# Weight staging through six buffers and three issuing engines instead of three buffers and two

### What does this kernel compute?

```python
xn = layernorm(x)                                  # x: (16, 2048, 1024)
q, k = xn @ W_q.T, xn @ W_k.T                      # 8 heads of 64
v = xn @ W_v.T
b = (q * k).sum(-1) / 8                            # per head
a = -softplus(xn @ W_alpha_w.T + W_alpha_b).sum(-1)
# per head: state_t = exp(a_t) * state_(t-1) + exp(b_t) * v_t, with its normalizer; y_t sums the heads
s = y @ W_o.T
gate = softmax(xn @ router_w.T + router_b).astype(bfloat16)
f = xn @ base_w.T + base_b + 2 * lora(xn @ lora_A, gate, lora_B)
out = x + s * silu(f)
```

### Which lines change?

The staging buffers go from three (`bsc`, `xb2`, `stg3`) to six (`stg4` to `stg6` are new tiles of 4 KB a partition). The streams go from three, two of them issued by ACT and one by GpSimd, to six, two each on ACT, SP and GpSimd. The casts alternate strictly between ACT and DVE, where two of three were ACT's. The small loads (`drb`, `dwab`, `dlb`, `dbb`) stay as they were, on `wf0` and `wf1` issued by ACT.

```diff
         sb("bsc", [128, D], F32)
-        sb("stg3", [128, D], F32)
+        for i in range(3, 7):
+            sb(f"stg{i}", [128, D], F32)
...
             widx = 0
-            stgs = ["bsc", "xb2", "stg3"]
-            streams = ["dma:wf0@act", "dma:wf1@act", "dma:wf2@pool"]
-            cast_eng = ["act", "dve", "act"]
+            stgs = ["bsc", "xb2", "stg3", "stg4", "stg5", "stg6"]
+            streams = ["dma:wf0@act", "dma:wf1@sp", "dma:wf2@pool",
+                       "dma:wf3@act", "dma:wf4@sp", "dma:wf5@pool"]
+            cast_eng = ["act", "dve", "act", "dve", "act", "dve"]
...
                 for k0 in range(0, KCH, step):
-                    stg = T[stgs[widx % 3]]
-                    E(streams[widx % 3],
+                    stg = T[stgs[widx % 6]]
+                    E(streams[widx % 6],
...
-                    if cast_eng[widx % 3] == "act":
+                    if cast_eng[widx % 6] == "act":
...
             def prep_w16(dw, dname):
                 nonlocal widx
-                stg = T[stgs[widx % 3]]
-                E(streams[widx % 3],
+                stg = T[stgs[widx % 6]]
+                E(streams[widx % 6],
```

### What did one profiled run look like?

One profiled execution on the slowest core, in us unless ns is written; L12 is line 12 of the kernel. 1 busy time (PEld: TensorE's weight loads), 2 busy tenths in 40 slices (PEclk: granted clock), 3 DMA queues, 4 the chain that ended last, 5 costly groups with the idle time before them and its releaser, 6 DMA issues.

```text
span 1399.9 us, 13867 instructions; the slowest of 8 cores (1389.4 to 1399.9 us)
## 1 busy us (share of the span) xinstructions
PE 962.2 (69%) x4000; PEld 393.7 (28%) x4000; DVE 529.7 (38%) x1203; ACT 440.5 (31%) x826; POOL 117.0 (8%) x136
## 2 busy tenths in 40 slices
PE   0310677777777777778777777878777777878775
PEld 0100233333232233333332333333332233333322
DVE  1011333343443433344433443344443443444443
ACT  1222223333323223333333233333333333333332
POOL 3000000000000000000000000000000000000000
PEclk9755578788787778887777778777777778777787
DMA  2646000000000000000000000000000000000000
GB/s 76 167 142 180 30 31 31 29 18 31 31 16 30 31 31 31 31 16 31 30 17 30 31 31 31 31 18 29 31 29 18 31 31 31 31 18 29 31 16 16
DMA packets 17296, 53.92 MB, mean 39 GB/s; under 512 B 3044, under 2 KB 3300, under 8 KB 17222
## 3 DMA queue, kind: packets, MB, share of 16 engines
q1 hardware_dynamic: 9792, 33.82, 7.0%
q10 hardware_dynamic: 5702, 12.92, 3.2%
q0 software_dynamic: 1728, 6.29, 1.6%
HBM read 36.12 MB, written 16.91 MB: 38 GB/s over the span
## 4 chain that ended last, share of the span: by engine, by line
PE 28%; DVE 22%; issue 16%; ACT 15%; DMA 14%; POOL 2%; DVEq 1%; ACTq 1%; POOLq 0%; SPq 0%
PE pv L589 8%; PE pq L672 5%; DVE wstf L687 4%; PE pk L672 4%; DMA selc<-pzs 3%; PE pal L743 3%; DMA pzs<-pzt 3%; ACT L764 3%; PE pw L743 2%; ACT bsc L764 2%; ACT xnt_h L465 2%; DVE ncsf L752 2%; DVE bsc L678 2%; DVE bsc L766 2%; ACT xnf L477 2%
## 5 line engine op out<-in xcount | busy, mean ns | idle before, releaser
L772 POOL TENSOR_TENSOR xb<-bsc,xb 128x1024 f32<-128x1024 f32 x32 | 76.4, 2389 | 764.9 <-DVE bsc L769 764.9
L426 PE MATMUL pv<-wv_h,xnt_h 128*128 128x512 bf16 x512 | 118.7, 386 | 19.3 <-ACT wv_h L338 19.3
L743 PE MATMUL pal<-wo_h,yt_h 128*128 128x512 bf16 x256 | 115.5, 603 | 18.0 <-ACT yt_h L730 13.2
L589 PE MATMUL pv<-wb_h,xnt_h 128*128 128x512 bf16 x512 | 118.3, 385 | 0.0
L672 PE MATMUL pq<-selc,bmptp 9*128 9x512 f32 x64 | 65.3, 1121 | 64.0 <-DMA selc<-pzs 64.0
L511 PE MATMUL pq<-wq_h,xnt_h 128*128 128x512 bf16 x256 | 67.2, 385 | 46.0 <-DVE wq_h L343 28.8
L678 DVE TENSOR_TENSOR bsc<-pq,m0r 128x512 f32<-128x512 f32 x32 | 22.1, 691 | 196.8 <-PE pq L672 196.8
L743 PE MATMUL pw<-wo_h,yt_h 128*128 128x512 bf16 x256 | 78.9, 437 | 4.8
L541 ACT ACT_TABLE_LOAD x31 | 39.8, 1283 | 127.7 <-DVE nmx L538 127.7
L766 DVE TENSOR_TENSOR bsc<-bsc,pal 128x512 f32<-128x512 f32 x32 | 22.0, 687 | 145.0 <-ACT bsc L764 145.0
L426 PEld LDWEIGHTS pv<-wv_h,xnt_h 128*128 128x128 bf16 x512 | 48.1, 99 | 81.8 <-issue 30.4
(11 more groups left out here) (154 smaller groups left out, 1369.3 us busy)
## 6 DMA issues: line engine op xcount, KB each, us to landing
xb<-x SPq DMA_DIRECT2D x32, 512.0 KB, 3.4
out<-xb SPq DMA_DIRECT2D x32, 512.0 KB, 2.7
stg<-wv POOLq DMA_DIRECT2D x3, 512.0 KB, 4.8
xb<-wv ACTq DMA_DIRECT2D x3, 512.0 KB
bsc<-wb ACTq DMA_DIRECT2D x3, 512.0 KB, 3.5
xb<-wb ACTq DMA_DIRECT2D x3, 512.0 KB
stg<-wo POOLq DMA_DIRECT2D x3, 512.0 KB, 4.8
bsc<-wo ACTq DMA_DIRECT2D x3, 512.0 KB, 3.7
```

What stands on the lines that cost most here:

```text
L426: last = e.matmul(dest_ap, xnth(k), wh[:, co:co + nblk], start=(k == 0), stop=(k == KCH - 1 and extra is None))
L589: last = e.matmul(dst, xnth(k), T["wb_h"][:, co:co + 512], start=(k == 0), stop=False)
L743: last = e.matmul(dst, T["yt_h"][:, k * 128:(k + 1) * 128], T["wo_h"][:, co:co + 512], start=(k == 0), stop=(k == KCH - 1))
L772: E("pool", lambda e, xt=xt: e.tensor_tensor(xt[:], T["bsc"][:], xt[:], op=ALU.add), reads=[T["bsc"], xt], writes=[xt])
```

### What were the times without the change?

| | |
|---|---|
| median of 3 runs | 1403.7 us (1400.22 to 1405.11) |
| profiled execution | 1401.71 us, span 1399.9 us (slowest core; the cores 1389.4 to 1399.9) |
| busy in the span: PE / PEld / DVE / ACT / POOL | 962.2 / 393.7 / 529.7 / 440.5 / 117.0 us |
| chain that ended last, shares | PE 28%, DVE 22%, issue 16%, ACT 15%, DMA 14% |
| one cast of a chunk: ACT (L338), DVE (L343) | 1057 ns, 694 ns |
| last cast of the preparation begins | 142.51 us |
| granted clock, 260:560, 560:860, 860:1160, 1160:1400 us | 0.80, 0.79, 0.76, 0.78 |

### Faster or slower?

Change in run time: -2.4%.

| | before | after |
|---|---|---|
| median | 1402.05 us (8 runs, 1400.22 to 1405.11) | 1367.92 us (8 runs, 1365.09 to 1375.84) |
| ratio | | 0.9759, 95% interval 0.974 to 0.9778 |
| profiled execution, span | 1401.71 us, 1399.9 us | 1367.71 us, 1365.9 us |
| last cast of the preparation begins | 142.51 us | 109.31 us |
| from there on, the loop (first `gf` ACTIVATE to the end of the span) | 143.47 to 1399.9: 1256.4 us | 110.28 to 1365.9: 1255.6 us |

The kernel is 34.1 us faster. The span is 34.0 us shorter, the preparation ends 33.2 us earlier, and the loop behind it is as long as it was. The whole gain lies in the preparation.

A forecast was written before the change was run, and what follows sets the result against it. Until about 143 us, the serial chain of weight preparation, not bandwidth, was taken to bound the kernel. Gains of 31, 3 and about 3 us were summed as 36, less 2 for buffer waits: 1369 us, range 1357 to 1384.

The forecast's parts named there:

- The stage is a latency chain, not a bandwidth limit: Weight preparation, until about 143 us: one serial chain, three chunks costing two load latencies, with DMA engines 63% busy at 180 GB/s.
- Six chunks cost two latencies and 2.9 us, 12.5 us; 31 us less over 36 chunks: Weight preparation: two ACT load latencies of 4.8 us plus casts and handovers per six chunks, 75 us for 36.
- The lora part about 3 us shorter, as the load behind it needn't wait for `bsc`: Weight preparation, first chunk after the lora load: no wait for the buffer, about 3 us less.
- The first chunks 3 us earlier, as SP needn't stand behind ACT's small loads: Start of the weight preparation: SP's load needn't stand behind ACT's small loads, 3 us less.
- Two us lost to buffer waits: Weight preparation: waits for staging buffers take 2 us off the gain.
- The sum, 36 us less 2: Whole preparation: gains put at 36 us, less 2 us for buffer waits, all on the path to the end.
- The loop unchanged: Loop over 32 slots behind the preparation: unchanged by the change.
- The slower rival: Loads stay at 180 GB/s, some 10 us gain; loop clock 0.76 throughout, some 15 us lost: 1409 us; no chance given.
- the two small terms: Weight preparation: SP's load not behind ACT's small loads, 3 us; no buffer wait after the lora load, about 3 us.

### Why was the prediction right?

The main cause: two of three weight loads were issued by ACT, in whose order each stood behind a cast that waited for an earlier load, so their latencies (from issue to landing) added up; the change leaves two such latencies in six chunks where there were four. Moving one of ACT's two load streams to SP, and nothing else, took 20.1 us off (ratio 0.9857, 0.9837 to 0.9877); with the casts alternating as well 28.4 us (0.9792, 0.9771 to 0.9813), still with three buffers; the whole change takes off 34.1 us (0.9759, 0.974 to 0.9778). Six staging buffers alone gave 4.5 us (0.996, 0.9945 to 0.9974). In the table, "six chunks take" is the time from ACT's load of chunk 3 to that of chunk 36, less the lora part (the small load of `lb` and what hangs on it), over 5.5:

| kernel | latencies in ACT's order, in six chunks | six chunks take, us | last cast begins, us | earlier by, us | time less by, us |
|---|---|---|---|---|---|
| before | 4 | 17.7 | 142.51 | | |
| six buffers alone | 4 | 17.2 | 138.88 | 3.6 | 4.5 |
| alternating casts alone | 3 | 15.0 | 129.44 | 13.1 | 13.5 |
| SP issue alone | 2 | 14.7 | 123.74 | 18.8 | 20.1 |
| SP issue and alternating casts | 2 | 13.5 | 117.74 | 24.8 | 28.4 |
| the change | 2 | 12.1 | 109.31 | 33.2 | 34.1 |
| the change, no chunk load on ACT | 0 | | 98.32 | 44.2 | 43.0 |

The gain follows the end of the preparation, within 1.3 us but for one row: the profiled execution with SP issue and alternating casts took 1376.47 us, 4.4 us over its median. The count of ACT's latencies is not the whole account, for three kernels share it and differ by 14 us at the last cast. In the two of them with three buffers, about half of the latencies on the chain (6 and 7 of 12) are of GpSimd's loads, each waiting for the cast that empties its one buffer; after the change, on the slowest core, all are ACT's. Nor is it the number of DMA queues that chunks are loaded through: with no chunk load on ACT there are two, SP's and GpSimd's, as there were before (ACT's and GpSimd's), and 43.0 us are gained.

Three lines for the points below: ACT's load of chunk 3 before, in the timeline, its load of chunk 36 after, in the timeline, and the first copy into `wab2` before, in the chain of waits:

```profile
32.11 0.39 ACTq L330 DMA_DIRECT2D bsc<-wq  x1
```

```profile
105.93 0.33 ACTq L332 DMA_DIRECT2D bsc<-wo  x1
```

```profile
25.03 1.67 DMA wab<-vh_h
```

Point by point:

- **The stage is a latency chain, not a bandwidth limit.** Right. The DMA share went from 0.63 at 180 GB/s to 0.75 at 248 GB/s in the fullest stretches, and with every chunk load taken off ACT to 0.90 at 285 GB/s, with the time falling each time. The prediction took 286 GB/s for full engines; 285 GB/s came with a tenth of their time still free. The Trainium skill, "DMA: Bandwidth & Descriptors", section "Specifications", puts the share of HBM bandwidth of one core at about 358 GB/s; no run here came to it over 35 us, though single slices of 2.75 us show up to 393 GB/s after the change.
- **Six chunks cost two latencies and 2.9 us, 12.5 us; 31 us less over 36 chunks.** Right within 4% on the six chunks. Between ACT's loads of chunk 3 and chunk 36 there were 106.87 us before (32.11 to 138.98) and 74.04 us after (31.89 to 105.93). Less the lora part (9.37 and 7.59 us), 33 chunks took 97.50 and 66.45 us: 17.7 and 12.1 us for six. The eleven chunk latencies on the chain after 31.89 us average 4.65 us (3.44 to 7.18), where 4.8 was put in: sharing the engines lengthened single loads, not their mean beyond the estimate. These 31.05 us are nearly the whole gain. That they equal the forecast 31 us is in part luck: for 33 chunks the forecast comes to 28.4 us, and the 2.6 us that it gave the first three did not come.
- **The lora part about 3 us shorter, as the load behind it needn't wait for `bsc`.** Right in kind, 1.8 us in size (9.37 to 7.59 us).
- **The first chunks 3 us earlier, as SP needn't stand behind ACT's small loads.** This term was wrong: chunk 3's load left 0.2 us earlier. SP's first load still stood behind two of the small loads, by its stream: it shares `wf1` with them, and SP waited 24.0 us for the load of `wab`. It then left at 26.06 us, where ACT had issued it at 27.44. A stream of its own for that load was not tried. But ACT had still to make two copies of 1 KB into `wab2`, and the first of them took 4.34 us with SP's two large loads just ahead of it, where it took 1.67 us before. The preparation also started 1.8 us later on that core (the load of `rml` at 14.56 instead of 12.75 us); over the eight cores it started between 11.85 and 13.68 us before and 11.85 and 14.56 us after, so this is hardly of the change.
- **Two us lost to buffer waits.** None is seen on the chain of the slowest core.
- **The sum, 36 us less 2.** Its terms (31, 3 and 3) make 37, less 2 is 35, and 35 is what separates 1369 from the 1403.7 us before. At the last cast 33.2 us were measured: 31.05, 1.8 and 0.2, and 0.15 in the last chunk. The sum came so near because its errors cancelled: the chunks behind the start gave 2.6 us more than forecast and the buffers cost 2 us less, the start gave 5.4 us less and the lora part 1.2.
- **The loop unchanged.** Right: 1256.4 and 1255.6 us from the first router exponential to the end. The slower rival, with the loop at a granted clock of 0.76 throughout and 180 GB/s for the loads, did not come: 0.79, 0.76 and 0.77 in the three stretches from 260 to 1160 us (0.80, 0.79, 0.76 before), and 248 GB/s. The mean of the three did fall by 0.01, and the loop took no longer. At 180 GB/s the 36 chunks of 512 KB take 105 us, so that rival's gain would have been about 1 us and the two small terms, some 7 us and not 10.

On the parts of the change: the alternation of the casts is worth 13.5 us alone and 8.3 us beside the SP issue (28.4 less 20.1). It is no matter of casting throughput. Alone, it lets two of ACT's loads leave together (0.4 us apart instead of about 4 us). Beside the SP issue, it leaves one ACT cast of 1.06 us and two DVE casts of 0.69 us on the chain in six chunks, instead of two of each: with the gaps between one engine's end and the next one's start an estimated 1.5 us, which times 5.5 is 8 us. The two profiled executions show less of it: what 33 chunks take besides latencies fell from 22.8 to 17.4 us, and the latencies themselves by 1.3 us. The buffers are worth some 5 us. The wait behind the lora load is about half of that, 2.4 us with the six buffers alone; the rest was not followed one by one.

The Trainium skill says in "DMA: Bandwidth & Descriptors", section "Issuing engines are not separate DMA queues", that loads issued by several engines interleave on the same 16 DMA engines, and that this saves only the time to initiate them, "which is usually small relative to the DMA itself". Here the measurement decides otherwise: initiating a load took ACT 0.33 to 0.54 us, but moving a third of the loads to SP gained 20.1 us. What is saved is the wait in front of the issue, in the order of an engine that also computes.

### What carries over to other kernels?

For a stage that streams through staging buffers, count the loads whose issuing engine has, ahead of them in its own order, work that waits for an earlier load: each puts a whole latency on the chain, and more buffers do not take it off. Issue such loads from an engine that has nothing else to do in the stage, and look also at which engine does the work between two loads. See, too, what else holds such a load: a stream that it shares with a small load of another engine (24.0 us here), or the one buffer of its own that a cast must empty first. Then see which small transfers share the DMA engines with the prefetch; to put those ahead of it is the next thing to try, and was not tried here.

### What did the hardware show that was not expected?

A copy of 1 KB inside SBUF, issued by ACT, takes longer beside large loads issued by SP. On the eight cores of a profile it took 1.61 to 1.67 us with none (before, and with the buffers or the casts alone), 3.02 to 4.00 us with one load of 512 KB issued by SP 0.65 us earlier (SP issue, three buffers), and 4.34 to 4.59 us with two (the change). With a third issued 0.3 us after the copy (no chunk load on ACT) it took 4.47 to 7.56 us, on four cores about as long as with two; 7.56 us is the slowest core alone. The loads of GpSimd issued ten and more microseconds earlier were there in all these kernels. Since ACT's next chunk work waits for this copy, the deeper prefetch loses at its start what it had gained there.

The Trainium skill, "DMA: Bandwidth & Descriptors", section "Queues, rings and completion order", says that each DMA engine serves the rings that have work in turn, a packet at a time. The delay by loads from another engine's ring agrees with that in direction; that it grows from one to two loads in the one ring of SP is not explained by it, and no run here looked into it.
